# Writing out the group and expert loops of a vision tower, with constant wait counts

### What is the reference?

```python
def reference(x, cls_tok, scharr, WQ, WK, WV, norm_gamma, slot_norm_gamma, slot_embeds, w1, b1, w2, b2):
    # x: (16, 3, 256, 256)
    gray = jnp.einsum('bchw,c->bhw', x, w)[:, None]
    edges = conv(gray, scharr)                       # two 3x3 filters
    h = jnp.sqrt(jnp.square(edges)).sum(axis=1) / 2
    h = jnp.concatenate([cls_tok broadcast, h], axis=1)   # (16, 257, 256)
    a = _layernorm(h)
    q, k, v = a @ WQ.T, a @ WK.T, a @ WV.T
    scores = q @ k.T * SCALE
    h = h + softmax(where(tril(scores) == 0, -inf, scores)) @ v
    xn = rmsnorm(_layernorm(h), norm_gamma)
    sn = rmsnorm(slot_embeds, slot_norm_gamma)       # (8, 128, 256)
    logits = jnp.einsum('bnd,esd->bnes', xn, sn)
    dispatch = jax.nn.softmax(logits, axis=1)
    combine = jax.nn.softmax(logits.reshape(b, n, e * s), axis=-1)
    slots = jnp.einsum('bnd,bnes->besd', xn, dispatch)
    hid = gelu(jnp.einsum('besd,edh->besh', slots, w1) + b1)   # 256 -> 1024
    eo = jnp.einsum('besh,ehd->besd', hid, w2) + b2
    return h + jnp.einsum('bmd,bnm->bnd', eo.reshape(b, e * s, 256), combine)
```

### What does the change do?

Every hardware loop becomes a Python loop that runs when the program is built: over the groups on all five engines, and over the experts or pairs of experts within a group. The group and the expert are then plain numbers, so that all wait counts are constants. The order of each engine's work and its buffers are the same.

```diff
         def over_groups(eng, body):
 
-            with eng.Fori(0, NG - 1) as g:
-                body(g, False)
-            body(NG - 1, True)
+            for g in range(NG):
+                body(g, g == NG - 1)
...
-                with sp.Fori(0, E // 2 - 1) as pair:
+                for pair in range(E // 2 - 1):
                     experts(pair, False)
                 experts(E // 2 - 1, True)
...
-                with pool.Fori(0, E - 1) as e:
+                for e in range(E - 1):
                     split_w1(e, 3)
...
-                with pe.Fori(0, E - 1) as e:
+                for e in range(E - 1):
                     for j in range(J):
...
-                with act.Fori(0, E // 2 - 1) as pair:
+                for pair in range(E // 2 - 1):
                     experts(pair, False)
...
-                with dve.Fori(0, E // 2 - 1) as pair:
+                for pair in range(E // 2 - 1):
                     experts(pair, False)
```

### What did one profiled run look like?

The page is one execution under the profiler, slowest core; times in us unless marked ns, Lnnn a source line. Parts: engine busy times, 40 slices in busy tenths (PEclk is TensorE's granted clock), DMA queues, the critical chain, the costliest instruction groups (busy, mean ns, idle before and its releaser), DMA issues.

```text
span 1461.4 us, 25706 instructions
## 1 busy us (share of the span) xinstructions
PE 1319.2 (90%) x8205; PEld 1164.8 (80%) x8205; DVE 1004.8 (69%) x1921; ACT 835.9 (57%) x1669; POOL 393.3 (27%) x315
## 2 busy tenths in 40 slices
PE   5867789999988798999989788999999888999998
PEld 4756668888888577888889666888888766888898
DVE  6655887777876596877787497777786578544444
ACT  3134677565645577556555387655654477656543
POOL 0002014444300213454401112444420211444430
PEclk9879999999999899999999799999999999999999
DMA  4000003434200003343300001434310001333310
GB/s 152 22 1 1 1 29 124 126 114 133 80 8 16 10 1 110 125 133 107 120 11 15 17 1 49 148 113 128 116 51 16 16 1 37 101 97 100 93 48 30
DMA packets 90401, 94.98 MB, mean 65 GB/s; under 512 B 6804, under 2 KB 82120, under 8 KB 90312
## 3 DMA queue, kind: packets, MB, share of 16 engines
q1 hardware_dynamic: 90312, 93.90, 20.3%
HBM read 86.03 MB, written 4.21 MB: 62 GB/s over the span
## 4 chain that ended last, share of the span: by engine, by line
PE 67%; DVE 18%; issue 6%; ACT 6%; DMA 1%; SPq 1%; DVEq 0%; POOL 0%; ACTq 0%; POOLq 0%
PE ps L531 21%; PE ps L533 20%; PE ps L532 20%; PE ps L536 4%; DVE ps L1440 2%; DVE d_lo L1393 2%; PE ps L550 2%; DVE cmx L1705 1%; DVE slot_lo L1745 1%; DVE tmx L1714 1%; ACT d_hi L984 1%; DVE cT_lo L1393 1%; DMA xrow<-in_x_dram 1%; DVE dT L1730 1%; ACT dT L1149 1%
## 5 line engine op out<-in xcount | busy, mean ns | idle before, releaser
L531 PE MATMUL ps<-w_hi,hT_lo 128*128 128x256 f32 x1024 | 294.5, 288 | 6.8 <-DVE hT_lo L1393 5.9
L533 PE MATMUL ps<-w_hi,hT_hi 128*128 128x256 f32 x1024 | 289.5, 283 | 0.0
L532 PE MATMUL ps<-w_lo,hT_hi 128*128 128x256 f32 x1024 | 289.2, 282 | 0.0
L484 POOL TENSOR_TENSOR w_lo<-w_in,w_hi 128x512 fp32r<-128x512 f32 x128 | 165.2, 1292 | 284.6 <-ACT w_hi L984 284.6
L1393 DVE TENSOR_TENSOR hT_lo<-ps,hT_hi 128x512 fp32r<-128x512 f32 x256 | 173.9, 687 | 86.0 <-ACT hT_hi L984 75.3
L1178 ACT ACTIVATE ps<-ps,b1T 128x512 f32<-128x512 f32 x256 | 168.0, 656 | 112.1 <-PE ps L533 112.0
L489 POOL TENSOR_TENSOR w_lo<-w_in,w_hi 128x512 fp32r<-128x512 f32 x128 | 165.9, 1296 | 244.2 <-DVE w_hi L1759 244.2
L531 PEld LDWEIGHTS ps<-w_hi,hT_lo 128*128 128x128 f32 x1024 | 195.1, 190 | 34.2 <-DVE eo_f L1766 11.0
L531 PE MATMUL ps<-slot_hi,w_lo 128*128 (+1 forms) x512 | 202.8, 396 | 3.3 <-DVE slot_lo L1745 3.3
L532 PEld LDWEIGHTS ps<-w_lo,hT_hi 128*128 128x128 f32 x1024 | 195.4, 191 | 9.0
L533 PE MATMUL ps<-slot_hi,w_hi 128*128 (+1 forms) x512 | 202.0, 394 | 0.0
(11 more groups left out here) (283 smaller groups left out, 2842.4 us busy)
## 6 DMA issues: line engine op xcount, KB each, us to landing
w_in<-in_L_ffn_w_dram SPq DMA_DIRECT2D x256, 256.0 KB, 2.7
xrow<-in_x_dram SPq DMA_DIRECT2D x14, 768.0 KB, 4.8
b_b<-in_L_ffn_b_dram SPq DMA_DIRECT2D x32, 128.0 KB, 3.1
out_dram<-fin SPq DMA_DIRECT2D x16, 256.0 KB, 2.1
gray<-gray SPq DMA_DIRECT2D x28, 112.0 KB, 2.4
x_p<-in_x_dram SPq DMA_DIRECT2D x2, 768.0 KB, 4.6
sn_n<-n_L_ffn_slot_embeds_dram SPq DMA_DIRECT2D x1, 1024.0 KB, 9.2
gray<-gray SPq DMA_DIRECT2D x28, 15.0 KB, 2.1
```

Of the source, the lines that this page charges most:

```text
L484: nc.gpsimd.tensor_tensor(w1_lo[:, q, :, :], w1_in[:, q % 2, :, :], w1_hi[:, q, :, :].bitcast(f32), ALU.subtract).then_inc(w1_split, 1)
L531: nc.tensor.matmul(o, w_lo, x_hi, start=first, stop=False, skip_group_check=shared)
L532: nc.tensor.matmul(o, w_hi, x_lo, start=False, stop=False, skip_group_check=shared)
L533: return nc.tensor.matmul(o, w_hi, x_hi, start=False, stop=last, skip_group_check=shared)
```

### How long did it take before?

| what | value |
|---|---|
| median of 3 runs | 1464.02 us (1459.45 to 1464.27) |
| the profiled execution | 1463.24 us, span 1461.4 us |
| TensorE matmul busy | 1319.2 us (90%) |
| VectorE busy | 1004.8 us (69%) |
| ScalarE busy | 835.9 us (57%) |
| GpSimd busy | 393.3 us (27%) |
| chain that ended last | PE 67%, DVE 18%, issue 6%, ACT 6% |
| instruction queues (DMA) | 0.69 MB and 0.39 MB |

### What was predicted before the run?

TensorE is busy for 90% of the span, but VectorE's gaps at the group loop's jumps lie on the path setting the end. Jumps 5.6 plus merged stage 3 gave 8.6 us: 1464.0 to about 1455 us, range 1447 to 1462.

### What happened to the run time?

Run time went down by 0.76%.

The change makes the kernel faster: 1452.45 us in the median (1450.43 to 1452.83), against 1464.14 us before; the ratio is 0.9924 with a 95% interval of 0.9902 to 0.9947. The profiled execution took 1452.13 us, with a span of 1450.2 us against 1461.4 us.

A forecast was written before the change was run, and what follows sets the result against it.

The forecast's parts named there:

- Both stops lie on the path, 5.6 us in all: Group loop's two jumps back: VectorE's idle 2.87 and 2.77 us before the dispatch's first maximum set the end; 5.6 us go.
- issue: At the group loop's two jumps back, VectorE's idle 2.87 and 2.77 us were said to be released by nothing else.
- Expert loops alone bring next to nothing: At expert boundaries TensorE does not wait for the loop; its only gap, 0.46 us, ends with VectorE's expert sum and stays.
- Constant counts are worth nothing in the dispatch: First maximum to first expert sum: 100.15 us with constant counts, 101.43 and 99.49 us from registers; no measurable gain.
- Constant counts are worth 3 us in the merged combine and attention: Merged stage, VectorE heavily loaded: removing register work ahead of waits saves about 1 us each of three times, an estimate.
- The rival, straight code that isn't fetched in time, at 1537 us: Each of 28 passes of TensorE's loop pays a 2.8 us stop, less 5.6 us; chance of slower by over 0.5%: 0.06.

### Why was the prediction right, and where its sum was not?

The kernel fell from 1464.1 to 1452.45 us; 1455 us had been forecast, from 1447 to 1462 us. The main cause is the jump back of the group loop: at each of its two jumps VectorE stood still for 2.87 and 2.77 us before the first maximum of the next group's dispatch (its logits, softmaxes and slots). From the last attention result to that maximum it was 5.2 and 5.1 us with the jump and 2.2 us without, 5.9 us of the 11.2 us between the two profiled spans. With the jumps alone gone the time fell by 0.38% (0.2 to 0.5%), about half of the full change's 0.76%. The other half lies in VectorE's wait counts and in TensorE's granted clock, as far as it could be placed.

- *Both stops lie on the path, 5.6 us in all: right, as far as the runs can tell.* With the groups written out, but every count still computed from registers, both stops were gone and the time fell by 0.2 to 0.5% (ratio 0.9962, 0.9946 to 0.9977), 3.4 to 7.9 us. With VectorE's group loop alone written out, which makes its counts constants too, it fell to 1456.73 us (ratio 0.9943, 0.9926 to 0.996), though TensorE still stopped for 1.62 us at the jump: VectorE's stop counts, TensorE's is hidden.
- *What the stop is.* The forecast said only "issue". With the loop kept and one prefetch hint at its head on each engine, VectorE's idle time fell from 2.87 to 0.67 us, and no packet of an instruction queue started any more between the last attention result and the maximum, where four and three had. That fits a wait for the code that is jumped to, but this is the author's reading: whose code a packet holds is not shown. With the hint the whole gained only 2.8 us (ratio 0.9981, 0.9971 to 0.999) of the 4.8 us by which last result to first maximum shrank; where the rest went is open.
- *Expert loops alone bring next to nothing: right.* With only these written out the ratio was 1.0006 (0.9987 to 1.0025). TensorE's wait at an expert's boundary was 0.46 us before and 0.42 us after the change.
- *Constant counts are worth nothing in the dispatch: right for the two profiles, not settled beyond them.* Four dispatches took 401.9 us before and 401.7 us after. But the 401.9 us hold one of 99.5 us at a granted clock of 0.97. In three other profiles with counts from registers the four took 403.4 to 405.7 us, and in three others with VectorE's counts constant 402.3 to 402.5 us; the two longest single ones, 102.3 and 102.5 us, ran at a clock of 0.93 instead of 0.95. Whether the counts or chance put the clock there, no run shows.
- *Constant counts are worth 3 us in the merged combine and attention: this step failed.* This is the stage that merges one group's combine with the next group's attention. At a granted clock of 0.98 it took, up to VectorE's last result, 73.82 us with counts from registers and 73.72 us with constants. VectorE was busy for some 46 of its 74 us, not heavily loaded as the forecast took it to be, so that register work can fit into its waits. What the counts do cost for certain lies in the experts, which the forecast left out: 160.43 us per group with the group number in a register, 159.93 us with it as a constant, 1.5 us for three groups. Most of it is in the last expert, where VectorE goes from instruction to instruction with hardly a wait (busy for 21.8 of 23.0 us): 23.04 against 22.61 to 22.64 us from expert sum to expert sum. In all the experts gave 2.7 us. Of the other 1.2 us, 0.7 us came when the group loop's jump went: the step from the second to the third expert sum fell from 23.1 to 22.9 us, with the counts still from registers; why, no run shows. The rest came with the expert loops.
- *Left out of the sum: TensorE's granted clock.* In the profile before, one merged stage ran at a granted clock of 0.93 and took 76.4 us instead of 73.8 us; none did after. That is nearly all of the 3.1 us that this stage gave. It is not shown to belong to the change: with the groups written out and counts from registers, one stage of three took 76.44 us at 0.93. Whole executions give the size of the clock's share: at a mean granted clock of 0.968 and 0.969 the kernel before took 1459.2 to 1462.5 us in eight executions, and the changed one 1450.4 to 1452.8 us in four. At a like clock that is some 9 us of the 11.7 us between the medians.
- *The rival, straight code that isn't fetched in time, at 1537 us: did not come.* An instruction queue moved 65 packets instead of 42, and the steps from expert sum to expert sum were 22.87 us instead of 22.9 us.

So the total came near partly by luck. The jumps gave 5.9 us where 5.6 us had been forecast; but the 3 us of the merged stage did not come, and 2.7 us in the experts, which had been put at nothing, took their place: 8.6 us both times. The rest of the 11.2 us is mainly the clock. What constant counts are worth in all isn't settled: the ratios with and without them, 0.9924 and 0.9962, lie some 5.6 us apart, and at a mean granted clock of 0.969 four executions with counts from registers took 1455.1 to 1457.2 us, one with plain group numbers 1451.8 us and one of the full change 1450.4 us. That is 4 us and more, of which the profiles place 1.5 us in the experts.

### What carries over to other kernels?

Look in a hardware loop over a long body (a pass took some 340 us here, 336.3 to 343.6) for an idle time with no releaser but issue on the first instruction behind the jump, on each engine, and count only that of the engine which the next stage waits for; write out that loop first, and keep inner loops if their boundary shows hardly a wait (0.46 us here): written out alone they gained nothing here (ratio 1.0006). A wait's count from a register cost 0.4 us here in a 23 us stretch in which its engine goes without a pause, and nothing in a stage with pauses, so look for it there. A pass that the loop leaves, or that is written out already, is a trial inside the profile, but only at a like granted clock: one low stretch of TensorE's clock cost 2.6 us here, nearly as much as a jump.

### What was not expected of the hardware?

The same idleness of TensorE was met with different clocks. In the kernel before, in windows of 5 us, the pause in group 0's merged stage (a wait of 3.08 us for VectorE), and the same pause in group 1's (3.08 us too):

```profile
464.00:469.00 5.00, 2.01 (x16) 2.01 (x17) 3.58 (x10) 1.17 (x3) 0.00 (x0) 1.00 0.13 48
469.00:474.00 5.00, 5.00 (x33) 4.46 (x32) 1.34 (x3) 2.23 (x5) 0.00 (x0) 1.00 0.01 3
...
805.00:810.00 5.00, 1.95 (x9) 1.95 (x10) 3.64 (x10) 1.23 (x3) 0.00 (x0) 0.71 0.14 50
810.00:815.00 5.00, 5.00 (x25) 4.86 (x25) 0.07 (x1) 1.05 (x3) 0.00 (x0) 0.60 0.01 3
```

TensorE was busy for 2 of 5 us both times; once the granted clock stayed at 1.00, once it fell to a mean of 0.71 and 0.60, and 25 matmuls went through in 5 us instead of 33. Behind the two waits the same matmuls took 0.28 and 0.42 us each. Setup shows the same: the first maximum of group 0 came at 143.3 to 148.6 us in the eight kernels' profiles, with a granted clock between 50 and 100 us of 0.80 in the early ones and 0.69 to 0.73 in the late ones. These 5 us are of the size by which executions of one kernel differ (1459.1 to 1467.0 us before, the fastest at a mean granted clock of 0.970, the slowest at 0.964). Nor was it expected that a prefetch hint that takes 4.8 us of stops away would give only 2.8 us (1.5 to 4.2 us) of time.
